# Attention and a mixture of experts on eight cores: the order in which weights are cast, loaded and matched to blocks of tokens

**Trace summary.** The page is one execution under the profiler, slowest core; times in us unless marked ns, Lnnn a source line. Parts: engine busy times, 40 slices in busy tenths (PEclk is TensorE's granted clock), DMA queues, the critical chain, the costliest instruction groups (busy, mean ns, idle before and its releaser), DMA issues.

```text
span 3936.2 us, 65543 instructions; the slowest of 8 cores (3837.4 to 3936.2 us)
## 1 busy us (share of the span) xinstructions
PE 3041.5 (77%) x23484; PEld 1938.2 (49%) x23484; DVE 1215.6 (31%) x1905; ACT 1110.5 (28%) x1730; POOL 599.7 (15%) x625
## 2 busy tenths in 40 slices
PE   0670586697677976698931999999999999999991
PEld 0540233243232423233321887887887887877870
DVE  0560253363445443366530111111111111111114
ACT  0410243343343433345650221221221221221220
POOL 0000000000000000000005222322223223222214
PEclk9795798898898988899955999999999999999995
DMA  9899999999999999991066346142241606241008
GB/s 132 195 139 142 116 118 116 118 117 114 120 111 119 107 121 115 119 116 28 12 259 258 133 167 234 31 167 98 86 162 34 230 18 241 100 154 34 18 12 352
DMA packets 143512, 498.28 MB, mean 127 GB/s; under 512 B 54210, under 2 KB 71234, under 8 KB 117360
## 3 DMA queue, kind: packets, MB, share of 16 engines
q0 software_dynamic: 82048, 369.99, 51.6%
q1 hardware_dynamic: 61168, 124.11, 9.8%
HBM read 914.92 MB, written 245.91 MB: 295 GB/s over the span
## 4 chain that ended last, share of the span: by engine, by line
PE 71%; DMA 11%; DVE 6%; another core or an unknown queue 6%; issue 4%; ACT 1%; POOL 1%; SPq 0%; DVEq 0%; ACTq 0%; POOLq 0%
PE psB L628 16%; PE psA L615 16%; PE psC L648 8%; PE acc L545 6%; DMA scr_att<-att 5%; PE ring L520 4%; PE ring L498 4%; DVE pm L722 3%; PE ring L470 3%; PE ring L478 3%; PE ring L487 3%; PE ring L526 2%; DMA wv_sl<-scr_wv 2%; DMA xst<-x_seq 1%
## 5 line engine op out<-in xcount | busy, mean ns | idle before, releaser
L722 DVE TENSOR_REDUCE pm<-ring 128x1 f32<-128x1024 f32 (+3 forms) x640 | 670.5, 1062 | 384.4 <-PE ring L498 235.6
L955 ACT ACTIVATE pT<-ring 128x1024 bf16<-128x1024 f32 (+3 forms) x640 | 572.5, 896 | 722.3 <-PE ring L526 428.5
L615 PE MATMUL psA<-xT,wbuf 128*128 128x256 bf16 x5888 | 655.2, 274 | 52.1 <-DVE z_sb L884 32.5
L628 PE MATMUL psB<-z_sb,wbuf 128*128 128x256 bf16 x5888 | 653.9, 273 | 0.2 <-ACT s_sb L1004 0.2
L615 PEld LDWEIGHTS psA<-xT,wbuf 128*128 128x128 bf16 x5888 | 576.7, 98 | 131.7 <-issue 58.6
L423 POOL DMA_INDIRECT wbuf<-scr_w,idxw x460 | 455.6, 990 | 1149.4 <-PE psB L628 419.2
L628 PEld LDWEIGHTS psB<-z_sb,wbuf 128*128 128x128 bf16 x5888 | 574.2, 98 | 66.1 <-issue 0.5
L997 ACT ACTIVATE x2t<-psA,bias 128x256 bf16<-128x256 f32 x368 | 172.2, 474 | 907.8 <-PE psA L615 802.1
L520 PE MATMUL ring<-qT,kT 64*128 64x512 bf16 (+3 forms) x1280 | 231.5, 354 | 168.4 <-DVE att L755 104.0
L545 PE MATMUL acc<-pT,vS 128*128 128x512 bf16 (+3 forms) x1280 | 345.7, 354 | 0.3 <-issue 0.3
L648 PE MATMUL psC<-wbuf,s_sb 128*128 128x512 bf16 x1472 | 333.7, 380 | 0.0
(11 more groups left out here) (123 smaller groups left out, 1682.9 us busy)
## 6 DMA issues: line engine op xcount, KB each, us to landing
scr_w<-wtab POOLq DMA_DIRECT2D x40, 4096.0 KB, 39.8
scr_y<-y_sb SPq DMA_DIRECT2D x92, 256.0 KB, 2.0
xst<-x_seq SPq DMA_DIRECT2D x32, 512.0 KB, 6.7
scr_xd<-zero_sb SPq DMA_DIRECT2D x1, 11776.0 KB, 238.0
xrow<-scr_xd SPq DMA_DIRECT2D x23, 512.0 KB
scr_att<-att SPq DMA_DIRECT2D x32, 256.0 KB, 20.1
x<-x_seq SPq DMA_DIRECT2D x16, 512.0 KB, 14.6
atl<-scr_att SPq DMA_DIRECT2D x16, 512.0 KB, 15.1
```

The costliest lines, as they stand in the source:

```text
L615: ins = t.matmul(ps[j][:, 0:TB], wb[:, o:o + 128], x[:, hc * TB:(hc + 1) * TB], start=(hc == 0), stop=(hc == HC - 1))
L628: ins = t.matmul(psB[j][:, 0:TB], wbuf[8 + gc // 2][:, o:o + 128], z_sb[:, f * TB:(f + 1) * TB], start=(f == 0), stop=(f == FC - 1))
L722: v.tensor_reduce(p4[:, a % 4, h, b:b + 1], ps[:, :].rearrange("p (r f) -> p r f", r=2)[:, :, 0:w], AX.XY, ALU.max).then_inc(sm["v_m"], 1)
L955: a.activation(pT[(n - 1) % NPB][:, :].rearrange("p (r f) -> p r f", r=2)[:, :, c0:512], ps[:, :].rearrange("p (r f) -> p r f", r=2)[:, :, ...
```

**Starting point.**

- median of 3 runs (lowest, highest): 3950.53 us (3940.35, 4057.24)
- profiled execution, its own time: 3937.72 us
- span of the slowest core in it: 3936.2 us
- TensorE busy (share of the span): 3041.5 us (77%)
- VectorE, ScalarE busy: 1215.6 us, 1110.5 us
- first K matmul of the attention on the chain of waits: 164.33 us
- first expert matmuls on the chain of waits: 2160.76 us
- start of the same expert matmuls of successive blocks on that chain: 2239.91, 2313.45, 2387.00 us
- first gathered row of the last stage on that chain: 3851.87 us

**Computes.**

```python
# x: (4, 4096, 1024) f32; 16 heads of 64; 8 experts, top 2, hidden size 2048
x = x + attention(layernorm(x))        # causal softmax attention, no output projection
h = layernorm(x)
logits = h @ gate_w + gate_b           # 8 experts
topv, topi = top_k(logits, 2); probs = softmax(topv)
for e in range(8):
    z = (h @ w1[e] + b1[e]) * (h @ w2[e] + b2[e])
    y = silu(z @ wg[e] + bg[e]) @ w3[e] + b3[e]
    out += sum(probs * (topi == e)) * y
x = x + out
```

**Modification.** Router: each of the first eight blocks is now the first 256 rows of a fixed expert (block b has expert b). The 15 blocks behind them take what the experts have beyond 256 rows, from expert 7 down to expert 0. Blocks 0 to 6 load their weights and biases by plain DMAs on SyncE's queue, block 7 by plain DMAs on GpSimd's queue straight from the f32 weights into SBUF with the cast on the way; blocks 8 to 22 load by indirect DMA as before. So expert 7 is never cast to HBM: of the 35 casts left, 33 are waited for ahead of the scatter of rows and two are issued behind it.

Attention: the first K, Q and V slabs are loaded straight from f32 at the head of GpSimd's queue; the rest of these weights is cast once 24 of the 32 tiles are normalized, instead of at the start. The zero fill of the scattered rows moves from SyncE's queue to ScalarE's. The attention's output tile has four buffers instead of two, and the V load stands ahead of the output stores in SyncE's program.

```diff
 NBLK = 4096 // TB + E - 1
+NDYN = NBLK - E
+NFIRST = 33
...
@@ -206,7 +210,7 @@
         nM = [asb(f"nM{j}", [128, 1024], BF16) for j in range(4)]
         pT = [asb(f"pT{j}", [128, 1024], BF16) for j in range(NPB)]
         ot = [asb(f"ot{j}", [128, 512], F32) for j in range(3)]
-        att = [asb(f"att{j}", [128, 512], F32) for j in range(2)]
+        att = [asb(f"att{j}", [128, 512], F32) for j in range(4)]
...
@@ -300,18 +305,11 @@
                     n = hp * 4 + g
                     q.wait_ge(sm["v_x"], 2 * n + 2)
                     q.dma_start(out=scr["att"][4 * g:4 * g + 4, :, hp * 128:(hp + 1) * 128].rearrange("a p d -> p a d"),
-                                in_=att[n % 2][:, :].rearrange("p (a d) -> p a d", a=4)).then_inc(att_sem[n % 2], 16)
-
-            q.wait_ge(sm["g_qkv"], 48)
-            load_k(0)
-            load_q(0)
-            load_v(0)
+                                in_=att[n % 4][:, :].rearrange("p (a d) -> p a d", a=4)).then_inc(att_sem[n % 4], 16)
+
             q.wait_ge(sm["v_xT"], NT_SEQ)
             q.dma_start(out=ident_f[:, :], in_=din["ident_f"]).then_inc(sm["q_const"], 16)
-            q.wait_ge(sm["g_ones"], 2)
-            q.dma_start(out=scr["xd"].rearrange("(n p) d -> p n d", p=128),
-                        in_=zero_sb[:, :].rearrange("p (o d) -> p o d", o=1).broadcast_to(
-                            [128, NBLK * NTT, D])).then_inc(sm["q_zero"], 16)
+            q.wait_ge(sm["g_qkv"], 48)
             for hp in range(NHP):
                 if hp % 2 == 0 and hp + 2 < NHP:
                     q.wait_ge(sm["p_k"], 16 * (hp // 2 + 1))
@@ -319,15 +317,16 @@
                 if hp + 1 < NHP:
                     q.wait_ge(sm["p_q"], 8 * (hp + 1))
                     load_q(hp + 1)
-                if hp:
-                    store_att(hp - 1)
                 if hp % 2 and hp + 1 < NHP:
                     q.wait_ge(sm["p_v"], 16 * (hp // 2 + 1))
                     load_v(hp // 2 + 1)
+                if hp:
+                    store_att(hp - 1)
             store_att(NHP - 1)
 
-            for j in range(2):
-                q.wait_ge(att_sem[j], 16 * NHP * 2)
+            q.wait_ge(sm["q_zero"], 16)
+            for j in range(4):
+                q.wait_ge(att_sem[j], 16 * NHP)
             for i in range(NT):
                 q.dma_start(out=x2[:, i * D:(i + 1) * D], in_=din["x_seq"][2 * i]).then_inc(xo_sem[i], 16)
                 q.dma_start(out=atl[i][:, :], in_=scr["att"][i]).then_inc(xo_sem[i], 16)
...
 
+            def load_biases(e):
+                q.dma_start(out=bias[e % 2][:, :], in_=din["btab"][e * 128:(e + 1) * 128, :]).then_inc(bs_sem[e % 2], 16)
+                q.dma_start(out=b3r[e % 2][0:1, :], in_=scr["b3"][e:e + 1, :]).then_inc(bs_sem[e % 2], 16)
+
+            def load_piece(e, c):
+                q.wait_ge(sm["g_cast"], 16 * (5 * e + c // 4 + 2))
+                r = (e * NCH + c) * 128
+                q.dma_start(out=wbuf[c][:, :], in_=scr["w"][r:r + 128, :]).then_inc(ws_sem[c], 16)
+
+            def store_y(b, m):
+                hh, tt = m // NTT, m % NTT
+                q.wait_ge(sm["v_y"], b * 2 * NTT + m + 1)
+                r = b * TB + tt * 128
+                q.dma_start(out=scr["y"][r:r + 128, hh * 512:(hh + 1) * 512],
+                            in_=y_sb[:, tt * D + hh * 512:tt * D + (hh + 1) * 512]).then_inc(y_sem[m], 16)
+
             load_rows(0)
+            load_biases(0)
+            for c in range(NCH):
+                load_piece(0, c)
             for b in range(NBLK):
                 if b + 1 < NBLK:
                     q.wait_ge(sm["p_xt"], NTT * (b + 1))
                     load_rows(b + 1)
-                for m in range(2 * NTT):
-                    hh, tt = m // NTT, m % NTT
-                    q.wait_ge(sm["v_y"], b * 2 * NTT + m + 1)
-                    r = b * TB + tt * 128
-                    q.dma_start(out=scr["y"][r:r + 128, hh * 512:(hh + 1) * 512],
-                                in_=y_sb[:, tt * D + hh * 512:tt * D + (hh + 1) * 512]).then_inc(y_sem[m], 16)
+                if b + 1 < E:
+                    if b:
+                        q.wait_ge(sm["a_s"], GC * b)
+                        q.wait_ge(sm["v_z"], FC * b)
+                        q.wait_ge(sm["p_c"], 2 * NTT * b)
+                    load_biases(b + 1)
+                if b + 1 < E - 1:
+                    for c in range(16):
+                        if c < 8:
+                            q.wait_ge(sm["p_a"], FC * b + 4 * (c // 2) + 4)
+                        else:
+                            q.wait_ge(sm["p_b"], GC * b + 2 * (c - 8) + 2)
+                        load_piece(b + 1, c)
+                for hh in range(2):
+                    for tt in range(NTT):
+                        store_y(b, hh * NTT + tt)
+                    if b + 1 < E - 1:
+                        for c in (16 + 2 * hh, 17 + 2 * hh):
+                            q.wait_ge(sm["p_c"], 2 * NTT * b + NTT * (hh + 1))
+                            load_piece(b + 1, c)
...
         def gpsimd_program(g):
-            g.dma_start(out=scr["wk"], in_=din["wk"]).then_inc(sm["g_qkv"], 16)
-            g.dma_start(out=scr["wq"], in_=din["wq"]).then_inc(sm["g_qkv"], 16)
-            g.dma_start(out=scr["wv"], in_=din["wv"]).then_inc(sm["g_qkv"], 16)
+            for buf, nm, sem in ((wk_sl, "wk", sm["g_wk0"]), (wq_sl, "wq", sm["g_wq0"]), (wv_sl, "wv", sm["g_wv0"])):
+                g.dma_start(out=buf[:, :], in_=din[nm][0:128, :]).then_inc(sem, 16)
...
             g.wait_ge(sm["g_gate"], 32)
-            g.wait_ge(sm["a_xn"], NT_SEQ)
+            g.wait_ge(sm["a_xn"], NT_SEQ - 8)
+            for nm in ("wq", "wk", "wv"):
+                g.dma_start(out=scr[nm][128:, :], in_=din[nm][128:, :]).then_inc(sm["g_qkv"], 16)
+            g.wait_ge(sm["g_qkv"], 48)
             g.dma_start(out=scr["b3"], in_=din["b3"]).then_inc(sm["g_cast"], 16)
             rows = 4 * 128
-            for n in range(E * NCH // 4):
+
+            def cast(n):
                 g.wait_ge(sm["g_cast"], 16 * (n + 1))
                 g.dma_start(out=scr["w"][n * rows:(n + 1) * rows, :],
                             in_=din["wtab"][n * rows:(n + 1) * rows, :]).then_inc(sm["g_cast"], 16)
-            g.wait_ge(sm["g_cast"], 16 * (E * NCH // 4 + 1))
+
+            def piece_free(b, c):
+                if c < 8:
+                    g.wait_ge(sm["p_a"], FC * (b - 1) + 4 * (c // 2) + 4)
+                elif c < 16:
+                    g.wait_ge(sm["p_b"], GC * (b - 1) + 2 * (c - 8) + 2)
+                else:
+                    g.wait_ge(sm["p_c"], 2 * NTT * (b - 1) + NTT * ((c - 16) // 2 + 1))
+
+            for n in range(NFIRST):
+                cast(n)
+            g.wait_ge(sm["g_cast"], 16 * (NFIRST + 1))
...
-            last_row = g.to_reg(E * NCH * 128 - 1)
-
-            g.wait_ge(sm["g_xd"], 32 * 16)
-            g.wait_ge(sm["q_x2d"], 16 * NT)
-            for b in range(NBLK):
-                j = b % 2
-                if b >= 2:
-                    g.wait_ge(sm["a_s"], GC * (b - 1))
-                    g.wait_ge(sm["v_z"], FC * (b - 1))
-                    g.wait_ge(sm["p_c"], 2 * NTT * (b - 1))
+            last_row = g.to_reg((E - 1) * NCH * 128 - 1)
+            for n in range(NFIRST, (E - 1) * NCH // 4):
+                cast(n)
+
+            for c in range(NCH):
+                piece_free(E - 1, c)
+                r = ((E - 1) * NCH + c) * 128
+                g.dma_start(out=wbuf[c][:, :], in_=din["wtab"][r:r + 128, :]).then_inc(w_sem[c], 16)
+            g.wait_ge(sm["g_cast"], 16 * ((E - 1) * NCH // 4 + 1))
+
+            for b in range(E, NBLK):
+                j, d = b % 2, b - E
+                g.wait_ge(sm["a_s"], GC * (b - 1))
+                g.wait_ge(sm["v_z"], FC * (b - 1))
+                g.wait_ge(sm["p_c"], 2 * NTT * (b - 1))
                 g.indirect_dma_start(out=bias[j][:, :], out_offset=None, in_=din["btab"],
-                                     in_offset=bass.IndirectOffsetOnAxis(ap=idxb[:, b:b + 1], axis=0)
+                                     in_offset=bass.IndirectOffsetOnAxis(ap=idxb[:, d:d + 1], axis=0)
                                      ).then_inc(b_sem[j], 16)
                 g.indirect_dma_start(out=b3r[j][:, :], out_offset=None, in_=scr["b3"],
-                                     in_offset=bass.IndirectOffsetOnAxis(ap=idx3[0:2, b:b + 1], axis=0)
+                                     in_offset=bass.IndirectOffsetOnAxis(ap=idx3[0:2, d:d + 1], axis=0)
                                      ).then_inc(b3_sem[j], 16)
                 for c in range(NCH):
-                    if b and c < 8:
-                        g.wait_ge(sm["p_a"], FC * (b - 1) + 4 * (c // 2) + 4)
-                    elif b and c < 16:
-                        g.wait_ge(sm["p_b"], GC * (b - 1) + 2 * (c - 8) + 2)
-                    elif b:
-                        g.wait_ge(sm["p_c"], 2 * NTT * (b - 1) + NTT * ((c - 16) // 2 + 1))
```

(123 more changed lines are left out.)

2 lines of the change are left out of this document (1 added, 1 removed).

**Outcome.** New time over old: 0.9088, so faster.

The changed kernel takes 3596.06 us (median; 3950.53 before), a ratio of 0.9088 with a 95% interval of 0.898 to 0.9195: about 9% faster. The profiled execution's slowest core (core 1) spans 3594.5 us, against 3936.2 us before (core 3).

The account below looks back on a forecast made before the run. The prediction took TensorE to bound the time, in two successive stages, standing still for DMAs in the attention. 3950 - 450 + 40 + 25 + 3 gave about 3,565 us; it predicted 3,560 us, range 3,450 to 3,670.

Parts of the forecast that it names:

- The waits in the attention: Attention: TensorE's waits for the second Q slab, output tile and V slabs go, about 385 us, leaving 15 us for Q.
- the casts would not take it back: Beside the attention: 33 casts at 39.8 us end near 1,510 us, about where the attention should end too.
- The start: First 100 us: with only three slabs ahead of x, the first K matmul comes 65 us earlier.
- The two late casts: First expert blocks: two casts take 80 us of DMA beside the first loads, costing 40 us of waiting.
- Expert 7 from f32: Block 7: loading takes up to 200 us against some 140 us available; 0 to 70 us of waiting, 25 taken.
- The plain loads: Blocks 0 to 6: 21 MB of weights each, 285 GB/s, keep up at about 60 us of DMA per block.
- the strongest way to the other side: Block loads: eight cores share less bandwidth, each of 15 loads exceeds 100 us, ending near 4,000 us; slower overall had 0.02.

**Why the prediction was right.**

Forecast were 3,560 us in a range of 3,450 to 3,670; measured were 3596.06 us, 9% less than the 3950.53 us before. The main cause is the one named: TensorE no longer stands still for DMAs in the attention. On the slowest core that stage shrank from 1819.1 to 1399.7 us, 419 us, more than the 342 us that this core gained in all; the start gained 23, and the stages behind the attention lost 101.

**The waits in the attention were sized well.** I read 156.1 us for the second Q slab, 159.1 us for the output tile and 83.7 us for the V slabs from TensorE's waits, 398.9 us in all, and forecast 385 of them to go. All went, with about 20 us on top, as much as TensorE's busy time fell (3041.5 to 3021.6 us); its granted clock between 700 and 900 us rose from a mean of 0.91 to 1.00. That the parts are the causes was shown for two: with two output buffers instead of four the attention took 174 us longer (1573.5 instead of 1399.2 us, median), and with the zero fill back on SyncE's queue 84 us longer, with 87.4 us of TensorE waiting for the second Q slab. The V load's place was not tried alone. Its 83.7 us rest on the two traces and on this: with the buffers or the zero fill put back, no wait for a V slab returned on any of the eight cores, so neither of these had removed it.

That the Q slab was held by its queue and not by the traffic is shown by the zero fill's move: on ScalarE's queue it still took 274.3 us to land, and the Q load beside it made nobody wait. Before, on SyncE's queue, it landed at 400.2 us, and a K slab issued behind it at 195 us landed only at 402 us, 207 us after its issue (31 us in the changed kernel); the second Q slab came at 438.9 us. The Trainium skill, "DMA: Bandwidth & Descriptors", section "Queues, rings and completion order", says that SyncE and ScalarE each own one row of queues and that a DMA engine goes round between the rows it has work for. By that rule a load on a row of its own need not wait for the whole of a long transfer on another, and the trace agrees.

**That the casts would not take it back was right, and only because expert 7 had left them.** Forecast was that the 33 casts ahead of the scatter end near 1,510 us. On the slowest core the last of them landed at 1509.1 us, 131 us before the row indices came. With the attention edits alone and all 40 casts, the kernel took 3742.9 to 3762.5 us; the attention ended equally early, but the second layernorm's loads starved beside the remaining casts, and the row indices came 318.6 us behind the attention instead of 93.3 (on one core; with 35 casts ahead of the scatter they came 130.4 us behind it in the median, with 33 of them 99.8). With the block edits alone it took 3948.2 and 3966.3 us, beside 3952.1 to 3993.8 us of the kernel before on the same chip: no difference. So the two halves are worth some 200 us and nothing apart, and about 350 together. The place where the block half is seen to pay is the casts: 33 or 35 and not 40 have to fit under the shorter attention. In the blocks themselves it pays nothing (1700.5 us in the median of the cores, 1675.0 before).

**The start was mis-sized: 65 us were forecast, 23 came.** On the slowest core the layernorm did end 59 us earlier (46 in the median of the cores), but the attention also waits for a 64 KB load of the f32 identity, which is issued only behind the layernorm and now took 38.03 us instead of 2.4, beside the casts of the Q, K and V weights, which the change had moved there, and the zero fill. I had not asked what else the first K matmul waits for. With the identity loaded at the start the first K matmul came at 118.2 us (median, 145.4 in the changed kernel) and the whole took 3569.9 to 3588.2 us; the rest of the 65 us is held by the last tiles of x, which now load beside the casts. Loading the first slabs straight from f32 was not tried without moving the casts.

**The two late casts were mis-sized: 40 us were forecast, about 66 came** (34 us to the first rows, 20 to the first expert matmul, 12 more to the first of block 0's last products, on the slowest core). The forecast took the 80 us that two casts last and put half of it on waiting. In the trace, from the last scatter to the first expert matmul were 80 us instead of 27, as long as the two casts: the first rows reached TensorE at 1718.8 us, when the first late cast had landed (1717.3 us), and the first expert matmul came at 1759.0 us, near the landing of the second (1764.1 us). I had counted the weights that share the DMA engines with a cast, but not the 512 KB of rows ahead of them, without which nothing starts; they came some 33 us later. Why they came no sooner is in the last section. With all 35 casts ahead of the scatter both gaps closed, by 68 us in the median, and the time fell to 3552.4 to 3574.4 us, not by the whole 68, because the casts then ran into the second layernorm's loads (row indices 31 us later).

**Expert 7 from f32 cost less than the 25 us forecast: its block took 83.2 us, 11 more than the 72.3 of the blocks before it.** I took the rate of the casts from HBM to HBM, 199 us for an expert. From the first issue at 2229.4 us to the last product that waited for a piece, at 2370.0 us, were 141 us, near the 140 us that I had put between the first free piece and the last need.

**The plain loads kept up, as forecast:** TensorE was busy in all 447 us of the stretch with blocks 1 to 6, so the strongest way to the other side, eight cores at once that need over 100 us for the loads of a block, did not come. But the DMA engines were 1.00 busy, so the spare time that I saw in 60 us of loads to a block of 73.5 us does not show.

**Not forecast was the last stage, 27 us longer** (115.8 instead of 89.0 us); see the last section. The start, the late casts and the last stage together cost more than the attention and expert 7 gave beyond their forecast, and the time came out 36 us above 3,560. Against their forecasts, the first three cost some 95 us more on the slowest core, and the other two gave some 48 more. That the two sides partly cancel is luck, though the range would have held without it.

**What to carry to other kernels.**

Waits of the bounding engine that end on a DMA are a good measure of what a buffer, an earlier issue or another queue is worth; but ask of each start that moves forward what else it waits for. Background casts are free only as long as the stage that covers them is long enough: when that stage is shortened, count them against its new end, and keep them out of the moments in which a small load decides when the next stage starts.

**What the runs showed of the hardware.**

A plain load beside a cast gets little. While 4 MB casts ran (HBM to HBM, 39.6 us each in the median), the DMA engines showed 0.99 to 1.02 busy and wrote 144 or 145 GB/s in all, and the two late casts still took 37 and 46 us; with 40 casts under the shorter attention, the loads of the second layernorm kept VectorE waiting for 238.5 us beside them. Without a cast the same engines wrote 380 GB/s in the last stage of the kernel before.

The packets (the pieces in which an engine moves a transfer) show why. Below are the DMA queues of the changed kernel's core 1 (queue, kind: packets, MB, share of the 16 engines' time), first while the rows are loaded beside the first late cast (1690 to 1714 us), then while the identity is (103 to 141 us). q0 carries GpSimd's casts, q1 SyncE's loads, q10 the zero fill on ScalarE's queue:

```profile
q0 software_dynamic: 80, 2.62, 96.8%
q1 hardware_dynamic: 80, 0.16, 3.3%
```

```profile
q0 software_dynamic: 160, 4.19, 98.2%
q10 hardware_dynamic: 143, 0.29, 2.0%
q1 hardware_dynamic: 144, 0.07, 0.9%
```

The queues get about the same number of packets, not of bytes. In the first stretch a packet of the cast holds 33 KB and, from the shares, takes about 4.6 us of an engine; one of the rows holds 2 KB and takes some 0.2 us. So a small load moves one small packet for each large one of the cast, and most of it is left when the cast ends: the rows got 0.16 MB of 0.5 in these 24 us.

The last stage is slower when the neighbouring core is in it as well. Before, cores 2 and 3 were not in it at the same time (3753.5 to 3842.6 and 3847.2 to 3936.2 us) and took 89.1 and 89.0 us; cores 6 and 7 shared about 65 us of it and took 105.0 and 102.4. The other pairs lie between: cores 0 and 1 shared 27 us and took 92.2 and 94.2, cores 4 and 5 shared 45 us and took 96.3 and 98.6. After, every pair is in it together, and it takes 106.2 to 115.8 us. With two output buffers in the changed kernel, cores 0 and 1 shared only 26 us and took 93.9 and 92.8 us, while the other six cores, in it for 77 us or more of core 0's 94, took 105.0 to 113.2 us. That points to the neighbour and not to the number of cores in the stage. It assumes that the cores' spans begin together, which the traces don't show, and the pairing was not tried by itself. The Trainium skill, "HBM Reference", section "Specifications (TRN2)", says that two cores share one stack of memory, about 358 GB/s each when both stream and about 425 alone; the traces agree in direction, with 380 GB/s for core 3 alone and 294 for core 1 in company.
